# Four transformer layers on one core: index row counted apart, first expert weights split ahead of the tokens, merges ahead of transposes, loads ahead of stores

**Trace summary.** How to read it: one execution, slowest core, us unless ns; L and a number is a source line. 1 busy time by engine, 2 the same in 40 slices (tenths; PEclk the granted TensorE clock), 3 DMA queues, 4 the chain that set the end, 5 groups by cost and what they waited for, 6 DMA issues and landing times.

```text
span 1259.9 us, 25694 instructions
## 1 busy us (share of the span) xinstructions
PE 1024.4 (81%) x8924; PEld 834.6 (66%) x8924; DVE 800.2 (64%) x1472; ACT 512.8 (41%) x1186; POOL 276.8 (22%) x430
## 2 busy tenths in 40 slices
PE   0287898999688799999977969997469999699957
PEld 0066888888366576666657955665359999556546
DVE  6585677777867677887834554343755555667544
ACT  1034555555256566666743420232034444222312
POOL 1012232332133323333213310000123233100021
PEclk9997899999589899999996989998669999899968
DMA  9546547864066777888700352981002213278301
GB/s 321 159 138 192 162 131 196 192 166 107 1 130 133 148 148 155 156 155 161 156 28 25 112 147 84 330 280 73 12 26 62 62 59 110 97 255 286 136 9 35
DMA packets 54641, 168.15 MB, mean 133 GB/s; under 512 B 10625, under 2 KB 29343, under 8 KB 49471
## 3 DMA queue, kind: packets, MB, share of 16 engines
q1 hardware_dynamic: 54592, 167.50, 49.3%
HBM read 145.77 MB, written 21.71 MB: 133 GB/s over the span
## 4 chain that ended last, share of the span: by engine, by line
PE 60%; DVE 19%; issue 7%; DMA 4%; SPq 3%; POOL 3%; ACT 3%; DVEq 0%; ACTq 0%; POOLq 0%
PE ps L898 57%; DVE sb_mx L1564 6%; DMA sb_wraw<-in_l_w 3%; SPq L345 3%; DVE sb_stat L1259 2%; PE ps L943 1%; PE ps L1210 1%; POOL sb_wlo L543 1%; POOL sb_rstd L527 1%; DMA sb_iota<-in_iota 1%; DVE sb_sg L1451 1%; DVE sb_x L1504 1%; DVE sb_hlo L1463 1%; DVE sb_xnT L1319 1%; ACT sb_sg L730 0%
## 5 line engine op out<-in xcount | busy, mean ns | idle before, releaser
L1564 DVE TENSOR_REDUCE sb_mx<-ps 100x1 f32<-100x482 f32 x384 | 224.4, 651 | 68.7 <-PE ps L898 65.8
L543 POOL TENSOR_TENSOR sb_wlo<-sb_wraw,sb_whi 128x512 fp32r<-128x512 f32 (+1 forms) x122 | 133.2, 1093 | 340.9 <-ACT sb_whi L703 174.3
L898 PE MATMUL ps<-sb_arena 128*100 128x256 f32 (+10 forms) x660 | 190.3, 437 | 7.3 <-DVE sb_arena L1606 3.7
L898 PE MATMUL ps<-sb_xhi,sb_whi 128*128 128x400 f32 x472 | 171.1, 363 | 28.9 <-POOL sb_wlo L543 26.0
L898 PE MATMUL ps<-sb_xlo,sb_whi 128*128 128x400 f32 x472 | 168.5, 357 | 0.0
L898 PE MATMUL ps<-sb_xhi,sb_wlo 128*128 128x400 f32 x472 | 167.7, 355 | 0.0
L898 PEld LDWEIGHTS ps<-sb_arena 128*100 128x100 f32 (+4 forms) x660 | 107.4, 172 | 81.3 <-issue 52.3
L898 PE MATMUL ps<-sb_arena,sb_tail 96*100 96x482 bf16 x384 | 138.1, 414 | 24.6 <-DVE sb_mx L1564 21.0
L1451 DVE TENSOR_TENSOR sb_sg<-sb_sg,sb_Wb 128x400 f32<-128x400 f32 x108 | 70.3, 651 | 113.7 <-ACT sb_sg L730 113.4
L898 PE MATMUL ps<-sb_tail,sb_arena 97*128 97x100 bf16 (+3 forms) x2304 | 133.6, 230 | 4.8 <-issue 3.4
L898 PEld LDWEIGHTS ps<-sb_tail,sb_arena 97*128 97x128 bf16 (+3 forms) x2304 | 117.3, 104 | 19.5 <-issue 5.1
(11 more groups left out here) (203 smaller groups left out, 1661.9 us busy)
## 6 DMA issues: line engine op xcount, KB each, us to landing
sb_arena<-in_ctxB SPq DMA_DIRECT2D x16, 1536.0 KB, 10.6
sb_arena<-in_ctxT SPq DMA_DIRECT2D x16, 1444.0 KB, 10.0
sb_wraw<-in_l_w SPq DMA_DIRECT2D x49, 384.0 KB, 4.5
sb_arena<-parts SPq DMA_DIRECT2D x32, 541.5 KB, 6.1
sb_arena<-in_ctxP SPq DMA_DIRECT2D x18, 722.0 KB, 13.0
parts<-sb_arena SPq DMA_DIRECT2D x48, 270.8 KB, 3.8
sb_arena<-in_ctxA SPq DMA_DIRECT2D x24, 512.0 KB, 8.7
sb_arena<-parts SPq DMA_DIRECT2D x32, 361.0 KB, 7.4
```

The lines of the kernel that those rows point to most:

```text
L543: pool.tensor_tensor(wlo[k][:, a:z], wraw[k][:, a:z], whi[k][:, a:z], ALU.subtract)\
L898: return pe.matmul(o, l, r, start=start, stop=stop, **kw)
L1564: dve.tensor_reduce(mx[:, h % GRP, j:j + 1], ps[0:Q, j, 0:AW], AX.X, ALU.max).then_inc(sem("l1_amax"), 1)
```

**Starting point.**

| | us |
|---|---|
| median of 3 runs | 1260.17 (1258.44 to 1262.22) |
| the profiled execution, its own time | 1261.66 |
| span of its profile | 1259.9 |
| TensorE busy | 1024.4 (81%) |
| VectorE busy | 800.2 (64%) |
| ScalarE busy | 512.8 (41%) |
| GpSimd busy | 276.8 (22%) |
| TensorE's waits for L543 (weight rests), 93 to 316 us | 16.6 in 8 waits, longest 4.5 |
| SyncE's stores at L393 waiting for L1305 (low part in the loop), 90 to 320 us | 116.9 in 24 waits |
| chain that ended last | TensorE 60%, VectorE 19%, DMA 4%, SyncE's queue 3% |

**Computes.**

```python
# x: 8 batches x 100 tokens x 256; ctx_2048: 8 x 1444 x 256
x = x + state_space(norm(x), ctx)        # layer 0: one scan over the context, per channel
x = x + experts0(norm(x))                # 16 experts, best 4, and a shared one; gated (silu)
x = x + attention16(norm(x), ctx, ctx)   # layer 1: 16 heads, causal
x = x + experts1(norm(x))                # 8 experts, best 2, low-rank additions to the weights
x = x + attention1(norm(x), cache...)    # layer 2
x = x + experts2(norm(x))                # 32 experts, best 8, rerouted by similarity
x = x + attention1(norm(x), memory)      # layer 3
x = x + experts3(norm(x))                # 32 experts, best 2, low rank
```

**Change tried.** The index row is counted on the gates' semaphore. The first two weight chunks of layer 0 are loaded before the key halves are stored; ScalarE and GpSimd split the first chunk before the tokens, in all four expert layers. All eight merges stand before the transposes of the second norm, two of them were behind the router's product. Eight buffers instead of four hold the first key halves. In the loop, a store goes out behind the load of one chunk later; the merged weights are stored chunk by chunk, the last two key units are read again at chunks 11 and 12, the first values at chunks 22 to 24.

```diff
-        split_a = [tl(1083 * i, 1083).bitcast(BF16)... for i in range(4)]
+        split_a = [t.bitcast(BF16)... for t in
+                   [tl(1083 * i, 1083) for i in range(4)] + [ar(1083 * i, 1083) for i in range(2)] + [tl(2304 + 1083 * i, 1083) for i in range(2)]]
...
-            load("in_const", iota[:, :], d["iota"].partition_broadcast(Q))
+            load("in_gate", iota[:, :], d["iota"].partition_broadcast(Q))
...
+            for c in range(2):
+                sp.dma_start(wraw[c][:, 0:FFN0.cols + D], d["l0_w"][c, :, :]).then_inc(sem(f"l0_w{c}"), 16)
...
+            def other_transfers(c):
+                if c >= 3:
+                    half_out(SPLIT_FIRST + (c - 3) // 2, (c - 3) % 2, split_f[(c - 3) % 2], f"out_f{(c - 3) % 2}")
+                if 2 <= c < 2 + FFN1.C:
+                    n = c - 2
+                    sp.wait_ge(sem("merged"), 2 * n + 2)
+                    sp.dma_start(merged_w[n, :, 0:FFN1.cols], mgu[:, n, :]).then_inc(sem("merged_out"), 16)
+                    sp.dma_start(merged_w[n, :, FFN1.cols:WC], mdn[:, n, :]).then_inc(sem("merged_out"), 16)
...
+                if 11 <= c < 13:
+                    ct_load("again_ct", c + 3)
+                if c >= 22:
+                    v_load(sp, 0, c - 22)
-            for c in range(FFN0.C):
-                if c >= 2:
-                    sp.wait_ge(sem("ffn_wl"), 2 * FFN0.base + 2 * c - 2)
+            for c in range(2, FFN0.C):
+                sp.wait_ge(sem("ffn_wl"), 2 * FFN0.base + 2 * c - 2)
                 sp.dma_start(wraw[c % 2][:, 0:FFN0.cols + D], d["l0_w"][c, :, :]).then_inc(sem(f"l0_w{c % 2}"), 16)
-                if c >= 2:
-                    half_out(SPLIT_FIRST + (c - 2) // 2, c % 2, split_f[c % 2], f"out_f{c % 2}")
-                first_loads(c)
+                other_transfers(c)
...
-            pool.wait_ge(sem("in_const"), 32)
+            pool.wait_ge(sem("in_const"), 16)
...
             def low_halves(f, n):
-                for m in range(DM):
-                    pool.wait_ge(sem("xhi"), DM * n + m + 1)
-                    pool.tensor_tensor(xlo[:, m, :], xnT[:, m, :], xhi[:, m, :], ALU.subtract).then_inc(sem("xlo"), 1)
...
-                f.loop(pool, step)
+                pool.wait_ge(sem("xn"), xn_count(f.norm))
+                step(0, 0)
+                for m in range(DM):
+                    pool.wait_ge(sem("xhi"), DM * n + m + 1)
+                    pool.tensor_tensor(xlo[:, m, :], xnT[:, m, :], xhi[:, m, :], ALU.subtract).then_inc(sem("xlo"), 1)
+                f.loop(pool, step, 1)
...
-            for c in range(6):
-                merge_copies(c)
-                if c in (1, 2):
-                    for n in (2 * c + 2, 2 * c + 3):
-                        if n == 4:
-                            act.wait_ge(sem("in_ct1"), 32)
-                        act.wait_ge(sem(f"out_a{n % 4}"), 32)
-                        high_part(n // 2, n % 2, split_a[n % 4])
-                if c == 3:
-                    for n in (4, 5):
-                        middle_part(n // 2, n % 2, split_a[n % 4])
+            merge_copies(0)
+            merge_copies(1)
+            act.wait_ge(sem("in_ct1"), 32)
+            act.wait_ge(sem("kl_done"), 3)
+            second_high(4, 5)
+            merge_copies(2)
+            merge_copies(3)
+            for n in (2, 3):
+                act.wait_ge(sem(f"out_a{n}"), 32)
+            second_high(6, 7)
+            for c in (4, 5, 6):
+                merge_copies(c)
+            for n in (4, 5):
+                middle_part(n // 2, n % 2, split_a[n])
+            merge_copies(7)
...
+            for n in range(2):
+                act.wait_ge(sem(f"out_a{n}"), 32)
+            first_weights(FFN0)
             transposed("n2")
+            tokens_high(FFN0)
             for n in (6, 7):
-                middle_part(n // 2, n % 2, split_a[n % 4])
-            tokens_high(FFN0)
-            def last_merges():
-                for c in (6, 7):
-                    merge_copies(c)
-                for n in range(4):
-                    act.wait_ge(sem(f"out_a{n}"), 64)
-                first_weights(FFN0)
-            router("l0", FFN0, last_merges)
+                middle_part(n // 2, n % 2, split_a[n])
+            router("l0", FFN0)
+            for n in (2, 3):
+                act.wait_ge(sem(f"out_a{n}"), 64)
             ffn(FFN0)
...
-            for c in range(6):
+            for c in range(FFN1.C):
                 merges(c)
...
             transposes("n2")
             router("n2", "l0", FFN0, 0)
-            for c in (6, 7):
-                merges(c)
             ffn(FFN0, "l0")
```

More of the change, by code:

```diff
@@ L230, in build @@
         orow, krow = (ar(T * u, T) for u in (KEPT - 1, KEPT))
-        split_a = [tl(1083 * i, 1083).bitcast(BF16).rearrange("p (t k) -> p t k", t=3) for i in range(4)]
+        split_a = [t.bitcast(BF16).rearrange("p (t k) -> p t k", t=3) for t in
+                   [tl(1083 * i, 1083) for i in range(4)] + [ar(1083 * i, 1083) for i in range(2)] + [tl(2304 + 1083 * i, 1083) for i in range(2)]]
         split_f = [ar(30400 + 1083 * i, 1083).bitcast(BF16).rearrange("p (t k) -> p t k", t=3) for i in range(2)]
@@ L395, in _ @@
             for n in range(2 * SPLIT_FIRST):
-                half_out(n // 2, n % 2, split_a[n % 4], f"out_a{n % 4}")
+                half_out(n // 2, n % 2, split_a[n], f"out_a{n % 4}")
             def ffn_loads(f, w):
@@ L417, in first_loads @@
                 if c == 9:
-                    sp.wait_ge(sem("kl_done"), 16)
                     for n in range(4):
                         sp.wait_ge(sem(f"out_a{n}"), 64)
+                    sp.wait_ge(sem("kl_done"), 16)
                     load("in_ones", arena[96:97, 0:11552], d["ones"])
-                    for n in range(3):
-                        v_load(sp, 0, n)
                 if 10 <= c < 22:
                     stack_load(sp, 0, (c - 10) // 3, (c - 10) % 3)
-            for c in range(FFN0.C):
-                if c >= 2:
-                    sp.wait_ge(sem("ffn_wl"), 2 * FFN0.base + 2 * c - 2)
+                if c == 11:
+                    sp.wait_ge(sem("merged_out"), 32 * FFN1.C)
@@ L433, in _ @@
-                first_loads(c)
-            half_out(UNITS - 1, 1, split_f[1], "out_f1")
+                other_transfers(c)
+            for h in range(2):
+                half_out(UNITS - 1, h, split_f[h], f"out_f{h}")
             for h in range(2):
@@ L449, in _ @@
                         v_load(sp, b, s - 1)
-            sp.wait_ge(sem("merged_out"), 32)
+            sp.wait_ge(sem("merged_out"), 32 * FFN1.C)
             sp.wait_ge(sem("l1_pv"), B * SETS + 2)
@@ L594, in _ @@
             low_halves(FFN0, 0)
-            pool.wait_ge(sem("merged_out"), 32)
+            pool.wait_ge(sem("merged_out"), 32 * FFN1.C)
             pool.memset(ot, 0.0).then_inc(sem("value_ones"), 1)
@@ L655, in merge_copies @@
                 act.wait_ge(sem("lora"), c + 1)
-                k = 6 if c >= 6 else 4 + 2 * (c % 2)
+                k = 4 + 2 * (c % 2)
                 act.activation(mgu[:, c, :], ps[:, k, :], ACT.Copy, scale=2.0).then_inc(sem("merged"), 1)
@@ L665, in _, with second_high @@
                 middle_part(n // 2, n % 2, split_a[n])
-            for c in range(6):
-                merge_copies(c)
-                if c in (1, 2):
-                    for n in (2 * c + 2, 2 * c + 3):
-                        if n == 4:
-                            act.wait_ge(sem("in_ct1"), 32)
-                        act.wait_ge(sem(f"out_a{n % 4}"), 32)
-                        high_part(n // 2, n % 2, split_a[n % 4])
-                if c == 3:
-                    for n in (4, 5):
-                        middle_part(n // 2, n % 2, split_a[n % 4])
+            def second_high(*ns):
+                for n in ns:
+                    high_part(n // 2, n % 2, split_a[n])
+            merge_copies(0)
[9 more added lines that the diff above has]
+            for c in (4, 5, 6):
+                merge_copies(c)
+            for n in (4, 5):
+                middle_part(n // 2, n % 2, split_a[n])
+            merge_copies(7)
             def transposed(name, dst=xnT):
@@ L683, in transposed, with router @@
                             .then_inc(sem("xnT"), 1)
-            def router(r, f, then=None):
+            def router(r, f):
                 act.wait_ge(sem("r_shift"), ROUTERS.index(r) + 1)
                 act.activation(rp[:, 0:B * f.E], rp[:, 0:B * f.E], ACT.Exp).then_inc(sem("r_exp"), 1)
-                if then is not None:
-                    then()
                 for j in range(2):
@@ L845, in _ @@
             sums_copies(B - 1)
+            first_weights(FFN1)
             transposed("n4")
             tokens_high(FFN1)
-            first_weights(FFN1)
             router("l1r", FFN1)
@@ L880, in _ @@
             single("l2a")
+            first_weights(FFN2)
             transposed("n6")
             tokens_high(FFN2)
-            first_weights(FFN2)
```

(13 more changed lines are left out.)

**After the run.**

| | before | after |
|---|---|---|
| median, 4 runs each | 1259.31 us | 1225.57 us (1224.49 to 1228.11) |
| span of the profiled execution | 1259.9 | 1224.5 |

What follows compares the result with a forecast made beforehand. The prediction took three waits, one behind the other on the chain, to bound the kernel, so their gains add: 12.5, 9.4 and 12 us sum to 34 us, giving 1226 us, range 1216 to 1238.

Steps and rivals of the forecast that it cites:

- The wait for the index row: Before token scaling: GpSimd's root waits until 44.18 us and VectorE idles 13.45 us; counting the row apart gains 12.5 us, merges' delay included.
- Eight merges may hold the transposes up by 1 us: On TensorE ahead of the transposes: eight merges take 21 us, start near 64 us and may delay the transposes by 1 us.
- That product can now start at 106.8 us: Between router product and first expert product: start at 106.8 us instead of 118.45 us; the stretch gains 9.4 us, not 11.7.
- the weight rows would be bound by VectorE's router: Behind the first expert product: weight rows need VectorE's router, ready at 114.75 us, instead of following at 124.2 us.
- Each load goes about 4 us sooner, so I count 12 us: Expert loop: loads moved ahead of stores that wait for VectorE go about 4 us sooner, gaining 12 of the 20 us.
- the 8 us that the forecast left to it: Expert loop: VectorE's and ScalarE's splitting stays, so only 12 of 20 us to the third expert layer's pace were counted.
- In the second layer the earlier split brings nothing: Second layer: the router's weights are ready only 0.2 us before TensorE, so splitting earlier there gains nothing.
- The way it could have ended slower: Split buffers free over 1.5 us later in each of 22 chunks take back 33 us, merges 2: 1261 us; chance 0.02.

**Why the prediction came out right, and which steps of it missed.**

The sum was 34 us in three terms, 12.5 for the index row less the merges' delay, 9.4 for the stretch from the router to the first expert product, and 12 for the loop over the chunks of the first expert layer; 33.7 us came. The terms measured 13.4, 7.9 and 12.0 us in the traces.

**The wait for the index row: right, and the main cause.** GpSimd waited on a semaphore that counted the identity and the index row together; the index row was queued behind 16 key loads and landed at 44.1 us, though GpSimd's work there uses the identity alone. VectorE stood still for 13.45 us behind it. With the row counted apart that wait is gone, and with it put back alone the kernel took 1241.17 us instead of 1225.57, the weight rows of the first expert layer (TensorE turning the router's weights) starting 13.4 us later. This is the largest single part of the gain.

**"Eight merges may hold the transposes up by 1 us": right.** The merges end at 84.7 us, and the transposes start 0.8 us later than the 13.4 us gained at VectorE's scaling of the tokens would let them. By the router's product 0.4 us of it is left, as TensorE comes to the transposes without a pause: they take 1.90 us, where they took 2.93 us after 5 us of idle time.

**"That product can now start at 106.8 us", as soon as the router's product is over: missed.** The first expert product waited 3.71 us more, for GpSimd's rest of the tokens. GpSimd's two splits took 9.7 us, while the same four instructions took 5.7 us before (twice 1.87 for the tokens, 1.26 and 0.73 for the weights), because VectorE was at work on the keys. For the same reason, and because the middle parts of two key halves now stand behind the tokens on ScalarE, VectorE opened its router at 94.4 us, 12.4 us earlier than before and not 13.4. That the weight rows would be bound by VectorE's router, and not by the product, held, by 0.3 us: TensorE's own 24 products ended at 102.5 us, the router at 102.76 us, the rows began at 102.82 us. The step was worth 7.9 us with the merges' delay in it, close to the 8.5 us that the forecast makes of it (12.5 and 9.4 less 13.4).

Of what brought it, the merges are the largest part that a run shows. With two merges put back behind the router's product, the rows started 3.5 us later (1229.52 us for the kernel); with the tokens split ahead of the weights again, only 0.2 us later (1227.32 us). The other 4 us or so stay open: neither the first loads, which now go ahead of the stores, nor the eight buffers were undone by themselves.

**"Each load goes about 4 us sooner, so I count 12 us": the size right, in part by luck, the cause half right.** The whole 12 us were put down to the stores that stood ahead of the loads. With the stores put back alone, the loop (from the second chunk's first product to the last down products, 181.5 us before and 169.4 us after) grew by 5.7 us in its trace (1229.66 us for the kernel). The forecast left out the transfers of 3, 1.4 and 1.5 MB, each a row of two or three issues in the same queue: with these put back alone the loop grew by 2.8 us (1232.01 us for the kernel), and in the chain of waits the store of a key half took 10.69 us behind three loads of values. With both put back it grew by 8.3 us, and the kernel took 1238.5 us, 12.9 us more, of which 1.6 us lie ahead of the loop. TensorE's waits in the loop for GpSimd's rests of the weights tell the same: 9.1 us before, none after, 6.0 us with the stores put back, 3.6 us with the large transfers, 7.4 us with both. So the two together made most of the 12 us, from 8.3 us in one trace to some 11 us by the medians; how they share it is known only roughly.

TensorE's clock has a part that the forecast did not have. The kernel before ran 29 us of the loop at a granted clock of 0.94, a mean of its two levels, 1.2 and 2.4 GHz, where the changed kernel had 1.00: 1.7 us. TensorE had just waited 1.9 us for weights there. With the stores put back the clock fell as well behind a wait of 2.3 us (0.90 over 17 us), but with the large transfers put back it stayed at 1.00 over 16 us behind a wait of 3.6 us, so a wait of this size does not always bring the fall. On the traces the 12.0 us are then these 1.7 us, the 8.3 us, about 1 us by which a better clock at the loop's start (0.90 against 0.84 in the changed kernel) made the kernel with both put back look too fast, and about 1 us that is open. The right total hides all this: 12 us was a fraction of the distance to another layer's pace, and no part of it was read from one wait.

Nor does the key splitting hold back the 8 us that the forecast left to it. In the changed loop a chunk takes 6.96 us while its 36 products alone take 6.84 us: 0.12 us, about 2 us in the 16 chunks from 131 to 242 us. Behind that the products set the pace by themselves, with the splitting still going on.

**"In the second layer the earlier split brings nothing": nearly.** It brought 0.4 us between transposes and weight rows: 0.2 us was all that had been seen between TensorE and the router.

**The way it could have ended slower did not come.** It was that stores, sharing the queues with loads issued ahead of them, would land later and hold ScalarE's buffers. They landed in 3.9 us at the median after, 3.8 us before, and the chain of waits through the loop holds no transfer.

**What to carry to other kernels.**

When several constants count on one semaphore, look at which of them the waiting engine uses: one that is queued last behind large loads sets the wait for all. In a queue that issues in program order, put what is needed next ahead of what waits for another engine, and cut large transfers into pieces between; each of the two paid here. A gain that rests on an order of work is best read mark by mark: a right sum can hold a term with the wrong cause.

**What the runs showed of the hardware.**

VectorE and GpSimd held each other up by whole instructions. GpSimd's timeline and VectorE's, in single instructions of the changed kernel:

```profile
86.57 4.01 POOL L544 TENSOR_TENSOR sb_wlo<-sb_wraw,sb_whi 128x512 fp32r<-128x512 f32 x1 [3.11 <-ACT sb_whi L715]
91.22 2.53 POOL L551 TENSOR_TENSOR sb_xlo<-sb_xnT,sb_xhi 128x800 fp32r<-128x800 f32 x1
```

```profile
87.72 0.91 DVE L1307 TENSOR_TENSOR sb_arena<-sb_arena,sb_tail 128x722 f32<-128x722 f32 x1
88.54 0.91 DVE L1307 TENSOR_TENSOR sb_arena<-sb_arena,sb_tail 128x722 f32<-128x722 f32 x1
...
91.95 2.57 DVE L1312 TENSOR_TENSOR sb_tail<-sb_arena,sb_tail 128x722 bf16<-128x722 f32 x1
```

A weight rest that took 1.26 us where nothing held it up (at 128.12 us in the kernel before) took 4.01 us while VectorE ran its two-input operations one after the other at their usual 0.91 us; a low part of a key half, 0.91 us elsewhere, took 2.57 us when a token rest had started before it. The Trainium skill, "SBUF — State Buffer", section "Who interferes with whom", says that a VectorE instruction with two SBUF inputs contends with a GpSimd instruction that reads SBUF; of VectorE's two-port modes it says that whoever issues first gets the shared ports for the whole instruction. The trace agrees with the first, and shows the second for these two-input operations too: the weight rest ends at 90.58 us, 1.1 us after VectorE's last operation in the row (88.54 + 0.91 = 89.45 us), and the low part ends at 94.52 us, 0.8 us after the token rest ahead of it (91.22 + 2.53 = 93.75 us). So putting a split on GpSimd early is not free while VectorE has two-input work.
